# A graph network's count build: out-degree products, zero products and end markers leave TensorE, four pairs of banks take turns, and the out-degrees are summed later

**Profile.** How to read it: one execution, slowest core, us unless ns; L and a number is a source line. 1 busy time by engine, 2 the same in 40 slices (tenths; PEclk the granted TensorE clock), 3 DMA queues, 4 the chain that set the end, 5 groups by cost and what they waited for, 6 DMA issues and landing times.

```text
span 7903.8 us, 132209 instructions
## 1 busy us (share of the span) xinstructions
PE 5452.6 (69%) x34773; PEld 3268.0 (41%) x34774; DVE 3716.0 (47%) x12527; ACT 1419.9 (18%) x4414; POOL 1922.7 (24%) x3005
## 2 busy tenths in 40 slices
PE   5999999869999999999321211111115899888883
PEld 1333333346666666666100000000002588877773
DVE  8888888733223444455100000000001488888887
ACT  0111233200000000000000000000000176665552
POOL 1222122100000000000577767777774000000000
PEclk8999999879999999999655555555556999999997
DMA  1000111135565656555433333333336555444442
GB/s 40 33 41 41 65 76 78 65 110 191 185 194 187 194 184 194 184 187 182 140 107 107 113 107 109 107 108 108 109 103 146 154 138 129 123 119 114 110 111 59
DMA packets 305154, 958.44 MB, mean 121 GB/s; under 512 B 55676, under 2 KB 124888, under 8 KB 285929
## 3 DMA queue, kind: packets, MB, share of 16 engines
q1 hardware_dynamic: 238729, 741.78, 30.4%
q0 software_dynamic: 66400, 216.36, 10.2%
HBM read 765.85 MB, written 192.08 MB: 121 GB/s over the span
## 4 chain that ended last, share of the span: by engine, by line
PE 48%; another core or an unknown queue 21%; DVE 13%; issue 12%; DVEq 2%; ACT 2%; SPq 1%; DMA 1%; ACTq 0%; POOLq 0%; POOL 0%; PEld 0%; PEldq 0%
PE banks L678 28%; PE banks L637 12%; DVE HSf L1028 3%; PE banks L632 2%; PE banks L627 2%; DVE HSf L1024 1%; DVE HSf L1035 1%; PE banks L668 1%; DVE HSf L1005 1%; PE banks L731 1%; ACT HSf L563 1%; PE banks L738 1%; DVE HSf L1030 1%; ACT AB L518 1%
## 5 line engine op out<-in xcount | busy, mean ns | idle before, releaser
L678 PE MATMUL banks<-HSf,AB 128*128 128x384 bf16 (+2 forms) x14406 | 2727.3, 338 | 1812.8 <-issue 1786.7
L678 PEld LDWEIGHTS banks<-HSf,AB 128*128 128x128 bf16 x14406 | 1417.4, 99 | 3012.7 <-issue 2160.9
L474 POOL DMA_INDIRECT HSf<-table_d,IX x1600 | 1515.0, 947 | 644.0 <-issue 488.6
L903 DVE TENSOR_REDUCE US<-banks 128x128 f32<-128x384 f32 (+1 forms) x294 | 164.1, 558 | 2977.4 <-remote 1738.4
L861 DVE TENSOR_SCALAR T<-T 128x784 bf16<-128x784 f16 x2352 | 985.1, 419 | 224.2 <-PE banks L637 208.1
L637 PE MATMUL banks<-T 128*128 128x392 bf16 x4704 | 965.6, 337 | 3.7 <-DVE T L862 3.0
L637 PEld LDWEIGHTS banks<-T 128*128 128x128 bf16 x4704 | 378.3, 99 | 565.0 <-DVE T L862 380.6
L862 DVE TENSOR_SCALAR T<-T 128x128 bf16<-128x128 f16 x2352 | 581.6, 247 | 0.0
L563 ACT ACTIVATE HSf<-HSf 128x130 f32<-128x130 f32 x1808 | 575.5, 392 | 0.5 <-DVE HSf L1039 0.5
L462 POOL DMA_DIRECT2D table_d<-T x1 | 2.5, 2545 | 2241.1 <-DVE HSf L879 2241.1
L518 ACT ACTIVATE AB<-banks 128x392 f32 x784 | 347.1, 494 | 1102.4 <-PE banks L641 1102.4
(11 more groups left out here) (212 smaller groups left out, 3554.2 us busy)
## 6 DMA issues: line engine op xcount, KB each, us to landing
AB<-counts_d SPq DMA_DIRECT2D x294, 800.0 KB
AB<-counts_d SPq DMA_DIRECT2D x294, 768.0 KB
HSf<-rows_d SPq DMA_DIRECT2D x452, 260.0 KB, 3.1
rows_d<-HSf POOLq DMA_DIRECT2D x100, 1040.0 KB
counts_d<-AB SPq DMA_DIRECT2D x49, 1568.0 KB, 5.2
HSf<-dst_d SPq DMA_DIRECT2D x452, 128.0 KB, 3.4
HSf<-table_d,IX POOLq DMA_INDIRECT x1600
table_d<-T POOLq DMA_DIRECT2D x1, 3185.0 KB, 28.0
```

What stands on the lines that cost most here:

```text
L474: g.indirect_dma_start(GS[:, t, :], None, table_d, bass.IndirectOffsetOnAxis(ap=IX[:, t:t + 1], axis=0)).then_inc(g_in[k], 16)
L678: ins = pe.matmul(agg[par][:, 0:wide], AB[:, k, (s - HA * h) * P:(s - HA * h + 1) * P], HS[:, (q - 1) & 1, s, 0:wide], start=(s == 0), sto ...
```

**Starting point.**

- median of 3 runs: 7905.56 us (7902.8 to 7907.33)
- profiled execution, first to last instruction: 7903.8 us
- PE, DVE, ACT, POOL busy: 5452.6, 3716.0, 1419.9, 1922.7 us
- count build, first to last one-hot of DVE: 96.5 to 1531 us
- first linear layer, then passes one to five: to 1677 us, then to 3772 us
- gather with pass six, edge layer, end: to 6065 us, to 7795 us, to 7903.8 us

**Computes.**

```python
edge_index = jnp.stack([src, dst])
# layer 0, three times: t = x @ W.T + b; agg = segment_sum(t[src], dst); x = relu((t + agg) / 2)
# layers 1 and 2: h = x @ W; out = D^-1/2 (A + I) D^-1/2 h + b, D from the in-degrees
# layer 3: attention over the edges; its batch norm runs over the rows x[src], x[dst] of all edges
hihj = jnp.concatenate([x[src], x[dst]], axis=-1)
```

**Modification.**

- The windows take turns with four pairs of banks instead of two (`WBUF = 4`), all eight banks; `psO` and `identb` are gone.
- The products of `edges_out`, the end marker and the first and last products on `psO` are gone. ACT waits for the window's last tile on `onehot_used` instead, with bounds that it loads itself, eight for eight windows.
- The two zero products of a window have one column instead of 392.
- In passes one to four a new function on DVE, `out_degrees`, reduces 12 or 13 of a block's 49 count blocks (one part for each pass) and adds them to `odeg`, ahead of `partA`. SP's `load` waits also for `od_read`, so that the buffer isn't overwritten.

```diff
+WBUF = 4
...
-                sp.wait_ge(window_copied, b * WPB + (WPB + 2))
+                sp.wait_ge(window_copied, b * WPB + (WPB + WBUF))
...
+                    if m < 4 and not (isinstance(b, int) and m == 0) or m == 4 and isinstance(b, int):
+                        sp.sem_inc(gate_s, 1)
+                        sp.wait_ge(od_read, m * NB + 2 if isinstance(b, int) else b + (m * NB + 1))
...
+            g.memset(odeg[:, :], 0.0)
...
-            act.sem_inc(window_copied, 2)
+            act.sem_inc(window_copied, WBUF)
+            act.wait_ge(tables_made, 1)
             with act.Fori(0, NB) as b:
+                e = loads(act, ENG.Activation, ends, b * WPB + 1, WPB, TOPJ)
...
-                    act.wait_ge(window_counted, b * WPB + (k + 1))
+                    act.wait_ge(onehot_used, e[k] * GW + KW)
...
-                                             ps[2 * (k % 2) + u][:, 0:HJ].rearrange("p (h d) -> p h d", d=8), ACT.Copy)
+                                             ps[2 * (k % WBUF) + u][:, 0:HJ].rearrange("p (h d) -> p h d", d=8), ACT.Copy)
...
-                    pe.matmul(ps[2 * q + u][:, 0:HJ], zz[:, 0:P], zz, start=True, stop=True)
+                    pe.matmul(ps[2 * q + u][:, 0:1], zz[:, 0:P], zz[:, 0:1], start=True, stop=True)
...
-                pe.matmul(ps[2 * q + 1][:, 0:1], zz[:, 0:P], zz[:, 0:1], start=False, stop=True, skip_group_check=True).then_inc(window_counted, 1)
-                if before is not None:
-                    edges_out(before)
...
+            with pe.Fori(0, NW // WU) as w4:
                 e = loads(pe, ENG.PE, ends, w4 * WU, WU + 1, TOPJ)
                 for q in range(WU):
-                    window(pe.snap(w4 * WU + q), q & 1, pe.snap((w4 - 1) * WU + (q + 2)), e[q], e[q + 1])
+                    window(pe.snap(w4 * WU + q), q, e[q], e[q + 1])
...
-            cp(identb, ident[:, :])
...
-            v.wait_ge(window_counted, NW + 1)
-            v.tensor_reduce(odeg[:, :], psO[:, 0:HJ].rearrange("p (h d) -> p h d", d=8), AX.X, ALU.add)
+            v.wait_ge(window_copied, NW + WBUF)
...
+            def out_degrees(q, b, par, n):
+
+                h0, h1 = ((0, 13), (13, HA), (HA, 37), (37, NB))[q - 1]
+                k = 2 * par + (q - 1) // 2
+                at = h0 - HA * ((q - 1) // 2)
+                v.wait_ge(a_in[k], n * 16 + 16)
+                link(v.tensor_reduce(od1[:, 0:h1 - h0], AB[:, k, at * P:(at + h1 - h0) * P].rearrange("p (h d) -> p h d", d=P), AX.X, ALU.add))
+                tt(odeg[:, h0:h1], odeg[:, h0:h1], od1[:, 0:h1 - h0], ALU.add).then_inc(od_read, 1)
...
+                        if 1 <= q <= 4:
+                            out_degrees(q, b, u & 1, i + (q - 1) * 24 if u == 1 else i + ((q - 1) * 25 + 1))
                         partA(q, b, u & 1)
                         partB(q, before, 1 - (u & 1))
```

More of the change, by code:

```diff
@@ L102, in build @@
         odeg = sb("odeg", [P, NB], f32)
+        od1 = sb("od1", [P, 13], f32)
         tabb = sb("tabb", [1, NB * 4], i32)
@@ L130, in build @@
         KR = Tf[:, 3180:3180 + 2 * KW].rearrange("p (k g) -> p k g", k=2)
-        identb = Tf[:, 6240:6240 + P // 2].bitcast(bf16)
         ol = Tf[:, 1600:1600 + GW * 64].bitcast(bf16).rearrange("p (k f) -> p k f", k=GW)
@@ L183, in build @@
         psH = ps[4:6]
-        psO = ps[6]
         edges_in = sem("edges_in")
@@ L213, in build @@
         onehot_used = sem("onehot_used")
-        window_counted = sem("window_counted")
+        od_read = sem("od_read")
         window_copied = sem("window_copied")
@@ L617, in _, with window @@
             pe.wait_ge(tables_made, 1)
[L619 to L629, removed]
+            def window(w, q, j0, j1):
                 pe.wait_ge(window_copied, w + 1)
                 for u in range(2):
-                    pe.matmul(ps[2 * q + u][:, 0:HJ], zz[:, 0:P], zz, start=True, stop=True)
+                    pe.matmul(ps[2 * q + u][:, 0:1], zz[:, 0:P], zz[:, 0:1], start=True, stop=True)
                 with pe.Fori(j0, j1) as j:
@@ L682, in mm @@
                         between()
-            pe.wait_ge(misc_copied, 2)
-            pe.wait_ge(window_copied, NW + 2)
+            pe.wait_ge(window_copied, NW + WBUF)
             turn(0, 0, 0)
@@ L871, in _ @@
             v.sem_inc(agg_read, 2)
+            v.sem_inc(od_read, 2)
             def split(q, b, t, w):
@@ L948, in _ @@
             XQ = XN[:, :, :].rearrange("p a f -> p (a f)")[:, 0:EDG]
-            nA = {0: 0, 1: 2, 2: 1, 3: 5, 4: 6, 5: 8, 6: 7}
+            def out_degrees(q, b, par, n):
[5 more added lines that the diff above has]
+                tt(odeg[:, h0:h1], odeg[:, h0:h1], od1[:, 0:h1 - h0], ALU.add).then_inc(od_read, 1)
+            nA = {0: 0, 1: 3, 2: 2, 3: 6, 4: 7, 5: 8, 6: 7}
             nB = {0: 4, 1: 4, 2: 4, 3: 4, 4: 4, 5: 5, 6: 0}
@@ L959, in _ @@
                 n0 = link.n
+                if 1 <= q <= 4:
+                    out_degrees(q, 0, 0, (q - 1) * 25)
                 partA(q, 0, 0)
```

**Predicted.** No engine alone was taken to bound the build: DVE waits for PE's window-end work and edges. Build 1194 + 73 + 25 = 1292 us; 7903.8 - 142.5 - 2.3 = 7759, about 7760 us; range 7690 to 7845 us.

**After the run.** Faster: a run takes 2.9% less time than it did.

The changed kernel takes 7675.43 us (median of 4 runs, 7663.96 to 7682.94); the kernel before took 7906.44 us beside it (4 runs, 7902.8 to 7912.76). The ratio is 0.9713 [0.97, 0.9726]: 231 us faster, and 85 us faster than forecast. The profiled execution has a span of 7666.7 us.

| stage | before | after | change | forecast change |
|---|---|---|---|---|
| count build | 1434.3 | 1219.5 | -214.8 | -142.5 (to 1292) |
| end of build to pass one | 146.2 | 144.2 | -2.0 | -2.3 |
| passes one to five | 2092.1 | 2091.2 | -0.9 | 0 |
| gather (beside pass six) | 2266.3 | 2264.6 | -1.7 | 0 |
| rest of pass six | 229.6 | 210.9 | -18.7 | 0 |

A forecast was written before the change was run, and what follows sets the result against it.

The forecast's parts named there:

- DVE's floor: Count build: 588 groups of four tiles at 2.03 us each on DVE, 1194 us.
- Edges: Count build, every fourth window where bounds are loaded: 98 edges at 0.75 us, 73 us; bounds 29 and 118 us.
- Together 0.75 us: Build's edges: DVE's wait for POOL (0.3 to 0.6 us) plus 0.2 us for PE's way to the first tile.
- The clock: Count build: a term of 25 us added to the build's sum for the granted clock.
- its clock a little lower in the build: Sign of being right: PE busy less and its granted clock a little lower in the count build.
- End of the build: After DVE's last one-hot: only the last window's products and copy stay, about 1.8 us, 2.3 us less.
- Windows on PE: Count build: a one-group window needs 1.65 us of PE instead of 2.41, under DVE's 2.0 us.
- Out-degrees at nothing: Passes one to four: DVE's reduction, about 2.2 us, fits pass four's 2.55 us wait with 0.35 us over; costs nothing.
- SP's wait at nothing: Passes one to four: SP's load waits for the reduction, some 4 us later in pass four; nothing, upper bound 15 us.
- Rest of pass six: Pass six after the gather: forecast change 0.
- edges nearly free: Rival: DVE's lead covers PE's loads, clock doesn't fall, edges 0.3 us, build 1223 us, about 7700 us; chance 0.13.
- rival of a second bound: POOL's keys or PE's sequencer hold a build group at 2.12 us, 53 us more, about 7810 us; chance 0.25.

The follow-up runs named there:

- Run 7: Four groups of POOL's keys instead of two: on the changed kernel with 16-bit bounds 7782.74 us, on the changed kernel with masked loop bounds 7716.66 us.
- masked control of before: The kernel before with its loaded loop bounds masked by an AND and no other edit: 7962.1 us, ratio 1.0082.
- run 3: The kernel before, loop bounds masked, with the out-degree products left out and `odeg` set to the constant 32: 7751.72 us, ratio 0.9819.
- table16: The changed kernel with its three tables of loop bounds in 16 bits instead of 32, no masks: 7877.02 us, ratio 0.9958.
- run 6: The changed kernel with loop bounds stored in 16 bits instead of 32, without masks (the kernel table16): 7877.02 us, ratio 0.9958.
- run 4: The changed kernel, loop bounds masked, with two pairs of banks instead of four: 7719.88 us, ratio 0.9774.
- run 9: The changed kernel, loop bounds masked, with pass four's out-degree reduction done twice for each block: 7793.07 us, ratio 0.9864.

**Why the prediction was wrong in its size.**

The direction and the mechanism of the gain held. What was wrong are three terms of what the build still costs: the floor, the edges and the clock. The profiled span is 7759 - 7666.7 = 92.3 us shorter than the sum. The build has 1292 - 1219.5 = 72.5 us of it, and the rest of pass six nearly all that remains.

- **DVE's floor, 1194 us at 2.03 us a group.** Tiles follow each other 0.496 us apart, 1.98 us a group, 1167 us in all, and 7 us of small delays: 1174 us. Too long by 20 us. The lower bound, 2.0 us, was the value.
- **Edges, 73 us.** They cost 45.8 us from start to start, 0.47 us each and not 0.75 (35.8 us or 0.37 us by the idle column, where about 100 us were forecast). This is the largest miss, 27 us. The failed step is "Together 0.75 us", with a value of 0.54 us for POOL and 0.2 us for PE added to it. POOL's part was in its forecast span of 0.3 to 0.6 us (0.39 us in the row shown, 0.41 us on average). PE's pause was real (0.98 us), but nearly all of it falls in time that DVE has already lost to POOL, and what sticks out is 0.06 us an edge on average. Run 7 shows it: with POOL's wait gone, PE's appears in its place, and the sum is the same.
- **The clock, 25 us.** No run shows this term: the granted clock of the build after is 0.99 to 1.00 without a fall, against 9 falls to 0.50 before, 41 us in all. The forecast of "its clock a little lower in the build" was the wrong way round. In the masked control of before there were 17 falls, and 16 of them went with the out-degree products alone (run 3). Falls came back in three ways: 43 and 44 in the builds with 16-bit bounds (table16 and four sets of keys), where PE's pause at the edge was longer (1.61 us in the timeline of run 6); 3 with wide zero products, where the pause was the same; and 2 or 3 where PE loads by window, with mostly shorter pauses (0.56 us on average). So the length of the pause alone doesn't tell. What separates before's pauses of 0.92 us, after which the clock fell, from after's of 0.98 us, after which it never did, isn't settled by these runs. Nor does the number of pairs decide it: four pairs take turns with a pause at every edge (0.95 us on average) and give 0 falls, and so do two (run 4).
- **End of the build, -2.3 us.** Found: -2.0 us (146.2 to 144.2 us); the reduction of the earlier trace rows is gone.
- **Windows on PE, "DVE should stop waiting for it inside four windows".** Right: 208.1 us of waits for PE became 0.2 us. That four pairs help was not right; they are worth 0.5 us, within what a build repeats by. The one-column zero products give 15.3 us, measured on the changed kernel, and the out-degree products 203.4 us, measured on the kernel before. That leaves -1.1 us of the 217.6 us for the marker and the pairs, about what a build repeats by.
- **Out-degrees at nothing, 0.35 us over in pass four.** Right: the reduction that follows waits 0.35 us for PE. The reduction takes 1.75 us for 12 x 128 in bf16; the row of f32 had 1.88 us for 13 x 128, and 13 x 128 in bf16 has 1.89 us at most. Reducing in bf16 was no faster here, as the longer value supposed: 1.75 / 12 = 0.146 us for 128 values, against 1.88 / 13 = 0.145 us in f32. The forecast's 0.35 us of cover would make run 9's added 1.77 us cost (1.77 - 0.35) x 49 = 70 us in pass four; it cost 62.5 us.
- **SP's wait at nothing.** Right: passes one to five 2091.2 us against 2092.1 us, and in passes one to four `turn` waits for DVE as long as before (18.3 us in all).
- **Rest of pass six.** It was taken as fixed. After the gather it takes 229.6 us before and 210.9 us after, and 215.3 to 234.8 us in the experiments, of either kernel and with no order: I take the 19 us for a draw of one execution and not for the change's. With the build's 72.5 us they make 91.2 of the 92.3 us. Why it varies wasn't tried.

The rival "edges nearly free" came nearest. Its 1223 us for the build (0.3 us an edge and no falls) is 3.5 us off, in part by luck: its floor is 20 us too long and its edges 17 us too cheap. Of the 25 us between its 7692 us and the span, the rest of pass six has 18.7. The rival of a second bound would have had 2.12 us for every group, and windows of one group take 1.99 us. POOL's two writes are slower beside a busy DVE, as that rival has it: in the trace before they took 0.24 and 0.38 us from 306.61 us on, among DVE's one-hots, and 0.20 and 0.19 us from 309.46 us on, where DVE stood still. The forecast took the sum of two waits where the later end alone counts, and added a cost for the clock that no run shows.

**What to carry to other kernels.**

When two engines pause at the same loop edge, the third pays up to the later end of the two, not their sum (here 0.67 us an edge with both pauses in its way and 0.68 us with PE's alone); find out whose pause is over last and price that one. Price it from start to start of the waiting engine's instructions, because an idle column can leave out part of it (here 35.8 of 45.8 us). Loading bounds for several windows at once beats loading them window by window, because a load of two numbers takes 0.54 us and one of five 0.58 us on PE (build 1300.3 against 1228.8 us). Work whose result can be had from data that another engine holds anyway (here the row sums of the counts) is free there if the gap is longer than the work: 1.92 us in a gap of 2.55 us cost nothing, and 1.77 us more cost 1.28 us.

**What was unexpected of the hardware.**

- The same fifteen bounds in 16 bits instead of 32 take POOL 3.35 us to load and not 1.50, and PE's five 1.22 us and not 0.58 (medians). That lengthened POOL's edge from 2.91 to 4.69 us and the build by 190.8 us (1219.5 to 1410.3 us). ACT's load of eight bounds didn't get longer.
- One AND on each loaded bound of a loop costs 19 us in a build of 1220 us, and some 25 us in an edge layer of 1523 us.
- The clock fell 0, 9 and 43 times in the builds of after, of before and of the 16-bit bounds, though PE stands idle at every edge in all three (0.95, 0.70 and 1.58 us on average).
